# A linear-recurrence mixer, attention and a dense mixture of experts on eight cores: queries and keys copied out first, half 1's norm after half 0's exponential, rounded matmuls first, gates from Tanh, the tail in pairs

## The chip, the cores and the metric

The kernel runs on all eight cores of one Trainium2 chip. Each core takes 128 of the 1024 positions of eight sequences and writes its own part of the output; the cores exchange nothing. The metric is the device time in microseconds (us) of the slowest core.

## What is computed

The input x has 8 sequences of 1024 positions with 128 features. The reference does this:

```
# mixer (one layer of a linear recurrent unit)
u = x @ W_in + b_in                       # three parts: real, imaginary, skip
h_t = lam * h_(t-1) + gamma * (u_re + i u_im)   # a scan over the positions
out = h.re @ W_mid0 - h.im @ W_mid1 + b + u_skip
y = layernorm(gelu(out @ w1 + b1) @ w2 + b2 + out)
x1 = layernorm(x + y)
# attention over the 8 sequences at each position, 16 heads of 8, 4 key/value heads
q, k, v = split(layernorm(x1) @ qkv.T)
h2 = x1 + softmax(causal(q k / sqrt(8))) v @ proj.T
# mixture of experts, all 8 experts computed for every token
l = layernorm(h2)
gate = softmax(l @ router.T)              # the two largest of 8 are kept, unscaled
result = layernorm(h2 + sum_e gate_e * (gelu(l @ w1_e) @ w2_e) + x1)
```

The sequence index plays the part of time in the attention: position p of sequence s attends to position p of the sequences 0 to s.

## The kernel before

A core's 1024 tokens are eight tiles of 128 tokens, one for each sequence. They go in two halves, q = 0 (tiles 0 to 3) and q = 1 (tiles 4 to 7). Each half has four banks of PSUM: `bank[q][0]` and `[1]` (named `sums` in the profile) and `bank[q][2]` and `[3]` (named `rest`).

Each engine has one program, an order of calls written out by hand (lines 344 to 369 for POOL, 700 to 752 for DVE, 853 to 908 for ACT, 1052 to 1096 for PE). Engines wait for each other on semaphores that count up. An engine never skips a step whose wait isn't met, so the order on each of them matters as much as the work. SP only issues the loads, and at the end the four stores of two tiles each (lines 250 to 252).

In the first third of the time the recurrence's history is summed by matmuls (line 936, in float32). Then comes, for each half:

- **Norm of x1 and projection.** DVE takes the statistics (`stats_z`), POOL the reciprocal roots (`rstd_xh`, `rstd_x1`, with the power operation of line 288), ACT normalises four tiles (`normalise_xh`), PE transposes them, ACT copies the transposes out with weight and bias (`evac_ln`, line 777), PE projects them (line 989) into two banks of two tiles, and ACT copies each bank in two steps: queries and keys to `qk` (line 784), values, repeated for four heads, to `vx` (line 785).
- **Attention.** Products of queries and keys are elementwise work, shared out by sequence: POOL has sequences 0, 1, 4, 5, 6, DVE has 2, 3, 7 (`qk_product`, line 222). DVE sums them, takes the maximum and shifts, ACT takes the exponential (`exp_scores`), DVE scales, both make the products with the values (`pv_product`, line 232), DVE sums those (`values_sums`, line 614). PE transposes, ACT copies (`evac_att`), PE projects (line 999), DVE adds x1 (`residual`) and takes statistics.
- **Norm of h2.** POOL: root and shift (`rstd_xh2`). ACT: four tiles (`normalise_xh2`). PE: transposes. ACT: `evac_l2` writes the transposed norm twice, exactly (`l2T`) and rounded for the faster matmuls (`l2_high`). POOL subtracts (`split_l2`) and leaves `l2_low`, what the rounding lost.
- **Router and gates.** PE multiplies `l2T` by the router's 8 columns (`route`). DVE shifts by the maximum (`top_logit`), the exponential comes from ACT for half 0 and from POOL's power operation for half 1, DVE divides by the sum, picks two of eight and writes `gates` (`gate`).
- **Experts.** `expert_in(q, e)` makes two banks of hidden values, each by three passes of a 128x128 weight over 512 columns (low weight x high, high weight x low, high x high; lines 1023 to 1025). ACT applies Gelu. `expert_out(q, e)` is 16 float32 matmuls (line 1038) into bank 2 or 3. For experts 0 to 3 ACT multiplies by the gate (`weigh`) and POOL adds; for 4 to 7 DVE does both (`accumulate`, line 660). `expert_out(q, e)` waits until the result two experts back has been taken from its bank, which for e = 2 means the gates and `weigh(q, 0)`. PE's order is `expert_in(q, e + 1)` ahead of `expert_out(q, e)`. Half 1's attention and norm are woven in between half 0's experts.
- **Last norm.** `accumulate_last` adds expert 7 in two pairs of tiles, takes the statistics of all four tiles, POOL makes one root, and DVE normalises the four tiles (`normalise_out`); SP stores each pair.

Of the kernel before, what the change touches and what calls it, by code (L numbers as in the profile page):

```python
# [48 lines left out]
def build(nc, vecs_d, win_d, xT_d, xprev_d, mixw_d, x_d, attw_d, ew1_d, ew2_d, out_d):  # L49
    with ExitStack() as ctx:  # L50
# [19 lines left out]
        euler = sb("euler", P, HALF, NE)  # L70
# [43 lines left out]
        rt = sb("rt", P, 1, NS, NE)  # L114
# [56 lines left out]
        qkv_ps, qkv_done = sem("qkv_ps"), sem("qkv_done")  # L171
# [5 lines left out]
        varC, rstdC, xh2_done = sem("varC"), sem("rstdC"), sem("xh2_done")  # L177
        l2_ps, l2T_done, l2_high_done, l2_low_done = sem("l2_ps"), sem("l2T_done"), sem("l2_high_done"), sem("l2_low_done")
        logit_ps, lshift_done, gexp_done = sem("logit_ps"), sem("lshift_done"), sem("gexp_done")
# [12 lines left out]
        def half(q):  # L192
            return slice(HALF * q, HALF * q + HALF)

# [61 lines left out]
        def _(pool):  # L256
# [11 lines left out]
            g.memset(euler[:], math.e)  # L268
# [72 lines left out]
            def rstd_out(q):  # L341
                rstd(varD, rstdD, 4, var_eps[:, 3, :], q)
# [26 lines left out]
            rstd_out(1)  # L369

        @block.vector
        def _(dve):
# [167 lines left out]

            def stats_y(q):
# [25 lines left out]
            def scores_products(q):  # L567
                dve.wait_ge(qkv_done, 4 * q + 4)
# [34 lines left out]
            def values_products(q):  # L603
                dve.wait_ge(probs_done, q + 1)
                for s in DVE_S[q]:
                    last = pv_product(v, s)
                last.then_inc(pv_dve, 1)

            def values_sums(q):
                dve.wait_ge(pv_dve, q + 1)  # L610
                for s in (*DVE_S[q], *POOL_S[q]):
                    if s in POOL_S[q]:
                        dve.wait_ge(pv_pool, sum(map(len, POOL_S[:q])) + POOL_S[q].index(s) + 1)
                    last = v.tensor_reduce(att[:, q, cols(s)], values(s), AX.X, ALU.add)  # L614
                last.then_inc(att_done, 1)
# [533 lines left out]
```

## Time and profile before

| what | value |
|---|---|
| median of 3 runs | 152.52 us (151.62 to 152.6) |
| the profiled execution's own time | 152.51 us |
| its span, slowest core (core 2) | 150.7 us |
| spans of the eight cores | 147.5 to 150.7 us |
| PE busy | 119.3 us (79%) |
| DVE busy | 102.2 us (68%) |
| ACT busy | 62.2 us (41%) |
| POOL busy | 58.2 us (39%) |
| mean granted TensorE clock of core 2 | 0.861 |

The span runs from the first to the last instruction of the core. Busy shares are means over stages that differ much, so the timeline of a stage says more than they do. The granted clock is the share of TensorE's full speed (2.4 GHz) that the chip allows; 0.50 is 1.2 GHz. In the chain of waits PE has 62%, DVE 14%, ACT 7%, and 9% are time in which the engine waited for nothing that the profile shows.

### The profile page before, as it was taken

The numbers are of one execution on the slowest core, as the hardware profiler recorded it, in microseconds if no ns is written. First come the engines' busy times: TensorE is split into PE (matmuls) and PEld (weight loads), VectorE is DVE, ScalarE is ACT, GpSimd is POOL, SyncE is SP. The second block draws the span as 40 slices with busy tenths as digits, with TensorE's granted clock in tenths as the row PEclk, the third lists the DMA queues.
The fourth block names the chain that finished last, engine by engine and source line by source line (L and its number), as shares of the span: only waits on it lengthen the run. The fifth ranks groups of instructions, "written<-read, shape, count | busy, mean of one in ns | idle before, by whom it ended". The sixth has DMA issues, their size and how long they took to land.

```text
span 150.7 us, 1835 instructions; the slowest of 8 cores (147.5 to 150.7 us)
## 1 busy us (share of the span) xinstructions
PE 119.3 (79%) x558; PEld 85.1 (56%) x558; DVE 102.2 (68%) x337; ACT 62.2 (41%) x135; POOL 58.2 (39%) x59
## 2 busy tenths in 40 slices
PE   0693999999999974737260499999999999999920
PEld 0332444444444733726140388899999799999910
DVE  1899998079989996858989779943242286403472
ACT  3014122730003139377711855466945357653300
POOL 6000008910000027290994099653726906640011
PEclk9997589999999999555555558999999999999995
DMA  4999999300000000000000000000000000200002
GB/s 92 197 329 296 323 335 351 143 0 0 0 0 4 0 0 2 0 0 0 2 0 0 0 0 4 0 0 0 7 0 0 0 2 4 70 0 0 0 0 70
DMA packets 4041, 8.41 MB, mean 56 GB/s; under 512 B 448, under 2 KB 1472, under 8 KB 3776
## 3 DMA queue, kind: packets, MB, share of 16 engines
q1 hardware_dynamic: 4032, 8.31, 17.7%
q8 instruction: 4, 0.07, 0.2%
q14 instruction: 5, 0.04, 0.1%
HBM read 7.78 MB, written 0.52 MB: 55 GB/s over the span
## 4 chain that ended last, share of the span: by engine, by line
PE 62%; DVE 14%; issue 9%; ACT 7%; POOL 3%; DMA 2%; POOLq 1%; DVEq 0%; ACTq 0%
PE sums L936 17%; PE rest L1038 14%; PE sums L1023 5%; PE rest L952 5%; PE sums L1024 4%; PE sums L1025 4%; PE sums L999 2%; PE rest L989 2%; DMA vecs<-vecs_dram 2%; PE rest L959 1%; PE sums L976 1%; DVE etmp L395 1%; PE rest L944 1%; DVE scores L574 1%; DVE xprev L614 1%
## 5 line engine op out<-in xcount | busy, mean ns | idle before, releaser
L1038 PEld LDWEIGHTS rest<-ew,xprev 128*128 128x128 f32 x240 | 28.8, 192 | 1.0
L1038 PE MATMUL rest<-ew,xprev 128*128 128x128 f32 x240 | 29.1, 275 | 0.0
L288 POOL TENSOR_TENSOR rs<-var_eps,minus_half 128x4 f32<-128x4 f32 x10 | 10.1, 1011 | 47.5 <-DVE var_eps L539 47.5
L936 PE MATMUL sums<-xprev,tableT 128*128 128x512 f32 x56 | 27.4, 638 | 0.0
L847 ACT ACTIVATE xprev<-sums 128x512 f32<-128x512 f32 x32 | 18.3, 612 | 9.8 <-PE sums L1025 9.3
L660 DVE SCALAR_TENSOR_TENSOR z<-rest,gates,z 128x128 f32<-128x128 f32 x28 | 8.0, 345 | 16.4 <-PE rest L1038 16.3
L936 PEld LDWEIGHTS sums<-xprev,tableT 128*128 128x128 f32 x56 | 11.1, 208 | 11.4 <-issue 11.4
L1023 PE MATMUL sums<-l_high,ew_low 128*128 128x512 f32 x32 | 14.7, 459 | 0.2 <-POOL l_low L320 0.2
L315 POOL TENSOR_TENSOR z<-z,post 128x512 f32<-128x512 f32 x8 | 10.2, 1277 | 8.2 <-ACT post L839 8.1
L1024 PE MATMUL sums<-l_low,ew_high 128*128 128x512 f32 x32 | 13.3, 414 | 0.0
L1025 PE MATMUL sums<-l_high,ew_high 128*128 128x512 f32 x32 | 13.0, 408 | 0.0
L839 ACT ACTIVATE post<-rest,gates 128x128 f32<-128x128 f32 x32 | 9.2, 375 | 8.5 <-PE rest L1038 5.8
L507 DVE CUSTOM_DVE_ANT_0 post<-sums,win,drive 128x256 f32<-128x256 f32 x16 | 7.6, 540 | 5.6 <-PE sums L936 5.6
L277 POOL TENSOR_TENSOR drive<-prod 128x512 f32<-128x512 f32 x2 | 2.6, 1292 | 20.1 <-DVE prod L467 20.0
L918 PE MATMUL rest<-xT,win 128*128 128x512 f32 x8 | 6.0, 923 | 5.1 <-DMA xT<-xT_dram 5.1
L232 POOL TENSOR_TENSOR prod<-post,vx 128x128 f32<-128x128 f32 (+4 forms) x5 | 8.6, 1744 | 3.6 <-DVE post L601 3.6
L768 ACT ACTIVATE table<-rest,derived 128x512 f32<-128x512 f32 x2 | 1.4, 687 | 20.3 <-PE rest L952 20.3
L222 POOL TENSOR_TENSOR prod<-qk 128x128 f32<-128x128 f32 (+4 forms) x5 | 7.9, 1607 | 0.0
L1023 PEld LDWEIGHTS sums<-l_high,ew_low 128*128 128x128 f32 x32 | 6.4, 200 | 2.3 <-ACT xprev L847 1.2
L760 ACT ACTIVATE tableT<-sums 128x256 f32<-128x256 f32 x7 | 2.7, 383 | 11.6 <-PE sums L928 11.6
L1025 PEld LDWEIGHTS sums<-l_high,ew_high 128*128 128x128 f32 x32 | 6.4, 201 | 1.5
L989 PE MATMUL rest<-attw,state 128*128 128x192 f32 x16 | 5.9, 546 | 1.7 <-ACT state L777 1.7
(163 smaller groups left out, 216.7 us busy)
## 6 DMA issues: line engine op xcount, KB each, us to landing
xprev<-xprev_dram SPq DMA_DIRECT2D x14, 256.0 KB, 9.1
ew<-ew_dram SPq DMA_DIRECT2D x2, 1024.0 KB, 15.1
xT<-xT_dram SPq DMA_DIRECT2D x2, 256.0 KB, 4.4
x_in<-x_dram SPq DMA_DIRECT2D x1, 512.0 KB, 9.8
out<-z SPq DMA_DIRECT2D x4, 128.0 KB, 1.8
mixw<-mixw_dram SPq DMA_DIRECT2D x1, 384.0 KB, 8.8
win<-win_dram SPq DMA_DIRECT2D x1, 192.0 KB, 7.9
attw<-attw_dram SPq DMA_DIRECT2D x1, 164.0 KB, 11.5
```

The costliest lines, as they stand in the source:

```text
L232: return g.tensor_tensor(o, pr, v, ALU.mult)
L288: g.tensor_tensor(rs[:, n, half(q)], var[:, half(q)], minus_half[:], ALU.pow).then_inc(rstd_sem, 1)
L315: g.tensor_tensor(res[:, half(q), :], res[:, half(q), :], by_seq(weighed[:, q, e % 2, :]), ALU.add).then_inc(added, 1)
L660: return v.scalar_tensor_tensor(res[:, n, :], moe_bank(q, e, n)[:, cols(n)], gates[:, n, e:e + 1], res[:, n, :], ALU.mult, ALU.add)
L839: last = a.activation(weighed[:, q, e % 2, cols(n)], bank[q][2 + e % 2][:, cols(n)], ACT.Copy, scale=gates[:, n, e:e + 1])
L847: a.activation(hT[:, q, e % 2, f, :], bank[q][f], ACT.Gelu_apprx_tanh).then_inc(hT_done, 1)
L936: last = t.matmul(bank[q][part], tableT[:, j, part, :], xprev[:, q, j, :], start=(j == 0), stop=(j == NCH - 1))
L989: last = t.matmul(bank[q][2 + m][:, 256 * k:256 * k + QKV], lnT[:, q, cols(s)], qkv_w, start=True, stop=True)
L1023: t.matmul(bank[q][f], wl, l2_high[:, q, :], start=True, stop=False)
L1024: t.matmul(bank[q][f], wh, l2_low[:, q, :], start=False, stop=False)
L1025: t.matmul(bank[q][f], wh, l2_high[:, q, :], start=False, stop=True).then_inc(h_ps, 1)
L1038: last = t.matmul(moe_bank(q, e, n)[:, cols(n)], hT[:, q, e % 2, f, cols(n)], ew2[:, e, f, :], start=(f == 0), stop=(f == NF - 1))
```

## The change

- **ACT.** `evac_qkv` copies queries and keys of both banks first and then the values of both, under two semaphores, `qk_done` and `vx_done`; who makes products of queries and keys waits for the first alone. `exp_scores(0)` goes ahead of `evac_ln(1)`. `evac_l2` writes `l2_high` ahead of `l2T`. The table of `Gelu_apprx_tanh` is preloaded ahead of the gates' function, which is now Tanh for both halves, and `gelu_expert(0, 2)` goes ahead of `weigh(0, 0)`.
- **DVE.** `gate` makes the exponential from Tanh of half the argument: (1 + t) / (1 - t), three more small steps. The value sums signal one by one; the last three of half 1 now stand around `top_logit(0)` and `gate(0)`. DVE normalises two of half 0's four tiles of h2 (`normalise_xh2`), ahead of half 1's `scores_shift`.
- **POOL.** It loses the gates' power operation and the memset for it; `rstd_x1(1)` goes behind `qk_products(0)`; the last root is taken in two pairs.
- **PE.** `first_in` does expert 0's four passes over `l2_high` first and the two over `l2_low` last, in both halves. In half 0 `first_in` and `expert_in(0, 1)` go ahead of `route(0)`.
- **Tail.** Statistics, root and normalisation of the output go by pairs of tiles.

```diff
@@ POOL
             def qk_products(q):
-                pool.wait_ge(qkv_done, 4 * q + 4)
+                pool.wait_ge(qk_done, 2 * q + 2)
             def pv_products(q):
                 pool.wait_ge(probs_done, q + 1)
+                pool.wait_ge(vx_done, 2 * q + 2)
-            def exp_gates(q):
-                pool.wait_ge(lshift_done, q + 1)
-                g.tensor_tensor(rt[:, 0, half(q)], euler[:], rt[:, 0, half(q)], ALU.pow).then_inc(gexp_done, 1)
-            def rstd_out(q):
-                rstd(varD, rstdD, 4, var_eps[:, 3, :], q)
+            def rstd_out(q, pair):
+                t = pair_of(q, pair)
+                pool.wait_ge(varD, 2 * q + pair + 1)
+                g.tensor_tensor(rs[:, 4, t], var_eps[:, 3, t], minus_half[:, 0:2], ALU.pow).then_inc(rstdD, 1)
-            for q in range(2):
-                rstd_y(q)
-                rstd_xh(q)
-                rstd_x1(q)
+            rstd_y(0)
+            rstd_xh(0)
+            rstd_x1(0)
+            rstd_y(1)
+            rstd_xh(1)
             qk_products(0)
+            rstd_x1(1)
             pv_products(0)
-            exp_gates(1)
-            rstd_out(0)
+            rstd_out(0, 0)
+            rstd_out(0, 1)
@@ DVE
+            def stats_out(q, pair):
+                t = pair_of(q, pair)
+                for n in range(t.start, t.stop):
+                    last = v.bn_stats(st[:, 3, n, :], res[:, n, :])
+                link(last)
+                for n in range(t.start, t.stop):
+                    last = v.bn_aggr(moments[:, 3, n, :], st[:, 3, n, :])
+                link(last)
+                v.tensor_scalar(var_eps[:, 3, t], moments[:, 3, t, 1], EPS, None, ALU.add).then_inc(varD, 1)
+            def normalise_xh2():
+                dve.wait_ge(rstdC, 1)
+                for n in (0, 1):
+                    last = normalise_tile(xh2[:, 0, cols(n)], h2[:, 0, cols(n)], 2, 3, n)
+                last.then_inc(xh2_dve, 1)
-                dve.wait_ge(gexp_done, q + 1)
+                dve.wait_ge(tanh_done, q + 1)
+                link(v.tensor_scalar(one_less, half_tanh, -1.0, 1.0, ALU.mult, ALU.add))
+                link(v.reciprocal(one_less, one_less))
+                link(v.scalar_tensor_tensor(pr, half_tanh, 1.0, one_less, ALU.add, ALU.mult))
             scores_pool_sum(1, 2)
+            normalise_xh2()
             scores_shift(1)
             softmax(1)
+            values_products(1)
+            values_sum(1, 7)
             top_logit(0)
-            values_products(1)
+            values_sum(1, 4)
             gate(0)
-            values_sums(1)
+            values_sum(1, 5)
+            values_sum(1, 6)
             residual(1)
@@ ACT
-                    a.activation(qk[:, t, :], bk[:, :, 0:160], ACT.Copy).then_inc(qkv_done, 1)
+                    a.activation(qk[:, t, :], bk[:, :, 0:160], ACT.Copy).then_inc(qk_done, 1)
+                for m in range(2):
+                    ...
                     a.activation(vx[:, :, t]...).then_inc(vx_done, 1)
             def evac_l2(q):
+                a.activation(l2_high[:, q, :], ...).then_inc(l2_high_done, 1)
                 a.activation(l2T[:, q, :], ...).then_inc(l2T_done, 1)
-                a.activation(l2_high[:, q, :], ...).then_inc(l2_high_done, 1)
-                for n in tiles(q):
+                for n in (tiles(q) if q else (2, 3)):
                     last = normalise(xh2[:, q, cols(n)], h2[:, q, cols(n)], 3, 1, n)
+            def tanh_gates(q):
+                act.wait_ge(lshift_done, q + 1)
+                a.activation(rt[:, 0, half(q)], rt[:, 0, half(q)], ACT.Tanh, scale=0.5).then_inc(tanh_done, 1)
             normalise_xh(1)
+            exp_scores(0)
             evac_ln(1)
-            exp_scores(0)
             evac_l2(0)
-            exp_gates(0)
             preload(3, ACT.Gelu_apprx_tanh)
             gelu_expert(0, 0)
             gelu_expert(0, 1)
+            tanh_gates(0)
+            gelu_expert(0, 2)
             weigh(0, 0)
-            gelu_expert(0, 2)
             gelu_expert(0, 7)
+            tanh_gates(1)
@@ PE
+            def first_in(q):
+                pe.wait_ge(l2_high_done, q + 1)
+                pe.wait_ge(ew1_low_done, 1)
+                for f in range(NF):
+                    wh, wl = weights_in(0, f)
+                    t.matmul(bank[q][f], wl, l2_high[:, q, :], start=True, stop=False)
+                    t.matmul(bank[q][f], wh, l2_high[:, q, :], start=False, stop=False)
+                pe.wait_ge(l2_low_done, q + 1)
+                for f in range(NF):
+                    wh, wl = weights_in(0, f)
+                    t.matmul(bank[q][f], wh, l2_low[:, q, :], start=False, stop=True).then_inc(h_ps, 1)
             transpose_xh2(0)
+            first_in(0)
+            expert_in(0, 1)
             route(0)
-            experts(0, 0, 3)
+            expert_out(0, 0)
+            experts(0, 1, 3)
             experts(0, 7, NE)
+            first_in(1)
             experts(1, 0, NE)
```

## Rows read from the trace of the kernel before

**Rows 1.** The page: span and granted clock in 40 slices.

```profile
span 150.7 us, 1835 instructions; the slowest of 8 cores (147.5 to 150.7 us)
...
PEclk9997589999999999555555558999999999999995
```

**Rows 2.** Timeline, core 2, first attention: start, us, engine, line [idle before <-releaser].

```profile
65.77 1.18 DVE L222 TENSOR_TENSOR prod<-qk 128x384 f32<-128x384 f32 x2 [1.96 <-ACT vx L785]
...
68.33 0.78 ACT L777 ACTIVATE state<-sums,vecs 128x512 f32<-128x512 f32 x1 [1.21 <-PE sums L976]
...
69.60 0.42 ACT L791 ACTIVATE post<-post 128x256 f32<-128x256 f32 x1 [0.49 <-DVE post L592]
...
72.95 1.61 ACT L804 ACTIVATE x_in<-z,shifts,rs 128x128 f32<-128x128 f32 x4
...
75.91 0.60 ACT L795 ACTIVATE state<-sums 128x512 f32<-128x512 f32 x1 [1.35 <-PE sums L976]
```

**Rows 3.** Timeline, core 2, from the norm of h2 to the experts.

```profile
82.41 1.65 ACT L804 ACTIVATE xprev<-drive,shifts,rs 128x128 f32<-128x128 f32 x4 [5.91 <-POOL shifts L293]
...
84.28 0.63 ACT L791 ACTIVATE post<-post 128x512 f32<-128x512 f32 x1 [0.22 <-DVE post L592]
...
85.27 0.78 ACT L800 ACTIVATE xprev<-rest,vecs 128x512 f32<-128x512 f32 x1 [0.36 <-PE rest L976]
...
86.10 1.88 PE L1010 MATMUL rest<-attw,xprev 128*128 128x8 f32 x8 [0.87 <-ACT xprev L800]
...
88.18 0.80 PE L1023 MATMUL sums<-l_high,ew_low 128*128 128x512 f32 x1 [0.20 <-POOL l_low L320]
```

**Rows 4.** Timeline, core 2, half 0's first experts.

```profile
88.72 1.28 ACT L764 ACT_TABLE_LOAD   x1
...
90.12 0.58 ACT L847 ACTIVATE xprev<-sums 128x512 f32<-128x512 f32 x1
...
91.24 1.48 DVE L648 TENSOR_TENSOR ranked<-rt 128x32 f32<-128x32 f32 x1
...
92.69 1.95 PE L1038 MATMUL rest<-ew,xprev 128*128 128x128 f32 x16
...
94.72 1.30 POOL L308 TENSOR_TENSOR z<-x_in,drive 128x512 f32<-128x512 f32 x1
...
96.16 1.14 ACT L839 ACTIVATE post<-rest,gates 128x128 f32<-128x128 f32 x4 [2.68 <-DVE gates L656]
...
99.33 1.95 PE L1038 MATMUL rest<-ew,xprev 128*128 128x128 f32 x16
```

**Rows 5.** Stretches: busy us of each engine, granted clock, DMA; core 2, core 1.

```profile
62.00:88.18 26.18, 12.97 (x44) 10.37 (x44) 20.76 (x51) 13.37 (x30) 14.64 (x15) 0.50 0.00 0
88.18:91.70 3.52, 3.52 (x8) 2.67 (x9) 3.42 (x6) 2.75 (x5) 3.52 (x2) 0.50 0.00 0
...
84.04:90.10 6.06, 6.06 (x16) 4.72 (x17) 5.89 (x11) 3.92 (x7) 6.06 (x3) 0.50 0.00 0
```

**Rows 6.** Timeline, core 2, half 1's gates and first experts; the last, chain of waits.

```profile
115.44 5.45 POOL L324 TENSOR_TENSOR rt<-euler,rt 128x32 f32<-128x32 f32 x1
...
119.19 1.30 ACT L847 ACTIVATE xprev<-sums 128x512 f32<-128x512 f32 x2 [4.15 <-PE sums L1025]
...
119.85 0.50 PE L1023 MATMUL sums<-l_high,ew_low 128*128 128x512 f32 x1
...
122.89 0.19 DVE L656 TENSOR_TENSOR gates<-ranked,losers 128x32 f32<-128x32 f32 x1
...
124.21 0.23 PE sums L1024
```

**Rows 7.** Timeline, core 2, after the last matmul.

```profile
145.68 0.38 DVE L533 BATCH_NORM_AGGREGATE moments<-st 128x2 f32<-128x6 f32 x4
...
146.34 1.02 POOL L288 TENSOR_TENSOR rs<-var_eps,minus_half 128x4 f32<-128x4 f32 x1 [11.03 <-DVE var_eps L539]
147.40 1.12 DVE L565 TENSOR_SCALAR z<-z,moments,rs 128x128 f32<-128x128 f32 x4 [1.13 <-POOL rs L288]
```

More of the change, by code:

```diff
@@ L193, in half, with pair_of @@
             return slice(HALF * q, HALF * q + HALF)
+        def pair_of(q, pair):
+            return slice(HALF * q + 2 * pair, HALF * q + 2 * pair + 2)
         def cols(n):
@@ L364, in _ @@
             split_l2(1)
-            exp_gates(1)
-            rstd_out(0)
+            rstd_out(0, 0)
+            rstd_out(0, 1)
             for e in range(ACT_E):
                 add_weighed(1, e)
-            rstd_out(1)
+            rstd_out(1, 0)
+            rstd_out(1, 1)
         @block.vector
@@ L604, in values_products @@
                 dve.wait_ge(probs_done, q + 1)
+                dve.wait_ge(vx_done, 2 * q + 2)
                 for s in DVE_S[q]:
@@ L607, in values_products, with values_sum @@
                 last.then_inc(pv_dve, 1)
[L609 to L615, printed above, removed]
+            def values_sum(q, s):
+                if s in POOL_S[q]:
+                    dve.wait_ge(pv_pool, sum(map(len, POOL_S[:q])) + POOL_S[q].index(s) + 1)
+                else:
+                    dve.wait_ge(pv_dve, q + 1)
+                v.tensor_reduce(att[:, q, cols(s)], values(s), AX.X, ALU.add).then_inc(att_done, 1)
             def residual(q):
@@ L641, in per_tile @@
                     return a.unsqueeze(2).to_broadcast([P, HALF, NE])
-                pr = rt[:, 0, t]
+                half_tanh, one_less, pr = (rt[:, n, t] for n in range(3))
                 total, inv = (rt1[:, n, t] for n in (1, 2))
-                dve.wait_ge(gexp_done, q + 1)
+                dve.wait_ge(tanh_done, q + 1)
+                link(v.tensor_scalar(one_less, half_tanh, -1.0, 1.0, ALU.mult, ALU.add))
+                link(v.reciprocal(one_less, one_less))
+                link(v.scalar_tensor_tensor(pr, half_tanh, 1.0, one_less, ALU.add, ALU.mult))
                 link(v.tensor_reduce(total, pr, AX.X, ALU.add))
@@ L682, in accumulate_last @@
                     dve.wait_ge(acc_done, ACC * (q + 1) - 1 + pair)
-                    for n in ts:
-                        last = v.bn_stats(st[:, 3, n, :], res[:, n, :])
-                link(last)
-                finish_stats(3, q, varD)
+                    stats_out(q, pair)
             def normalise_out(q):
-                dve.wait_ge(rstdD, q + 1)
-                for n in tiles(q):
-                    last = normalise_tile(res[:, n, :], res[:, n, :], 3, 4, n)
-                    if n % 2:
-                        last.then_inc(y_done, 1)
+                for pair in range(2):
+                    dve.wait_ge(rstdD, 2 * q + pair + 1)
+                    t = pair_of(q, pair)
+                    for n in range(t.start, t.stop):
+                        last = normalise_tile(res[:, n, :], res[:, n, :], 3, 4, n)
+                    last.then_inc(y_done, 1)
             def mixer_biases():
@@ L727, in _ @@
             values_products(0)
-            values_sums(0)
+            for s in (2, 3, 0, 1):
+                values_sum(0, s)
             scores_products(1)
@@ L799, in evac_l2 @@
                 act.wait_ge(l2_ps, q + 1)
+                a.activation(l2_high[:, q, :], bank[q][2], ACT.Identity, bias=vec("l2b"), scale=vec("l2w")).then_inc(l2_high_done, 1)
                 a.activation(l2T[:, q, :], bank[q][2], ACT.Identity, bias=vec("l2b"), scale=vec("l2w")).then_inc(l2T_done, 1)
-                a.activation(l2_high[:, q, :], bank[q][2], ACT.Identity, bias=vec("l2b"), scale=vec("l2w")).then_inc(l2_high_done, 1)
             def normalise(dst, src, n_rs, n_shift, n):
@@ L822, in normalise_xh2 @@
                 act.wait_ge(shiftC, q + 1)
-                for n in tiles(q):
+                for n in (tiles(q) if q else (2, 3)):
                     last = normalise(xh2[:, q, cols(n)], h2[:, q, cols(n)], 3, 1, n)
                 last.then_inc(xh2_done, 1)
-            def exp_gates(q):
+            def tanh_gates(q):
                 act.wait_ge(lshift_done, q + 1)
-                a.activation(rt[:, 0, half(q)], rt[:, 0, half(q)], ACT.Exp).then_inc(gexp_done, 1)
+                a.activation(rt[:, 0, half(q)], rt[:, 0, half(q)], ACT.Tanh, scale=0.5).then_inc(tanh_done, 1)
             def weigh(q, e):
```

32 lines of the change are left out of this document (14 added, 18 removed).

## The prediction

> **What bounds the kernel now.** I read the page first: span 150.7 us on core 2, and a TensorE clock that is granted in full except in three stretches, of which the longest covers slices 17 to 24 of 40, some 60 to 90 us [rows 1]. Its own time was 152.51, 1.8 above the span and beside the median of 152.52, so what the span gains or loses I add to 152.5.
>
> Then the timeline from the middle on, which has two parts. From 61 to 88 us the engines hand one small tile round: normalise on ACT, transpose and project on PE, scores, softmax and values on DVE and POOL [rows 2, 3]. PE is busy for 12.97 of 26.18 us there, and the clock stays at half [rows 5]. From 88.18 almost to the end PE runs the sixteen experts nearly without a break. So two things count: when the experts' matmuls begin and how soon they get the full clock; and what is left behind the last one [rows 7]. The second half of attention lies beside the first half's experts.
>
> **The change part by part.**
>
> *Queries and keys first.* DVE's products waited for the second copy of values [rows 2]. Copying both q/k tiles first releases them at 65.25 in place of 65.77, so the first scores, softmax and values come 0.52 earlier: scores are shifted at 69.04, the exponential runs 69.08 to 69.50, the value sums end at 74.18. POOL starts 1.1 earlier because one reciprocal root is moved behind its products; nobody waits for that.
>
> *Exponential ahead of the second half's transposed norm.* In before the order cost nothing (norm 68.33 to 69.11, exponential 69.60 [rows 2]). Now the norm could start at 68.7 but goes after the exponential, at 69.40, 1.07 later than it did. PE's second projection follows it, 1.1 later; so does the second q/k copy, which now starts at 73.2, and behind both value copies the four x1 normalisations (1.61, from 72.95 before) run from 74.33 to 75.9. The copy of the transposed attention is the next on ACT: 75.87, against 75.91 [rows 2]. The 0.5 gained on DVE is gone: ACT's queue is what is late next. Where a core's projections run at full clock, up to 0.5 survives.
>
> *Norm of h2 split.* Four tiles take ACT 1.65 [rows 3]. Two on each engine end at 83.35 in place of 84.07. DVE pays two of four tiles that take 1.12 [rows 7], about 0.56, ahead of the second half's maximum. So its second exponential goes from 84.28 to 84.80, and ACT has it in front of the transposed norm, whose transposes are ready at 84.5. The copy thus starts at 85.33; it was 85.27. Gain again zero.
>
> *Rounded passes first.* Now the rounded copy comes first and ends at 86.10. Four of the six matmuls of expert 0 need only that: they start at 86.15 in place of 88.18 [rows 3], 2.03 earlier. POOL's low part still ends at 88.20, so the last two start at 88.25. Expert 1 needs expert 0's first Gelu: its last low pass lasts to 88.25 + 0.80 (the time of the first matmul after a pause [rows 3]), Gelu takes 0.58 [rows 4], so 89.72. It takes 2.7 at half clock, to 92.45. Then the router's eight matmuls, which had run for 1.88 in the time PE waited for POOL [rows 3], stand in PE's queue: 1.8 at half clock. expert_out(0, 0) starts at 94.2; it was 92.69 [rows 4]. If the clock rises where it did, expert 1 ends at 92.05, the router takes half as long, and this gives 92.9. So the early start is all paid back by two waits (0.2 and 0.5) and the router.
>
> *The clock.* Before, the full clock came back 3.5 us after 88.18 on core 2, and 6.1 us after the first expert matmul on core 1, with PE busy throughout at 0.50; the router's eight-column matmuls just ahead did not shorten that [rows 5]. Broken work did not bring it back (26.18 us at 0.50 [rows 5]). In the new order PE's runs of wide matmuls are 1.9, 0.9 and 2.7 us, and then 1.8 of eight-column ones. I bound the return: at the old 91.7, or 3.5 to 6.1 after the next unbroken run begins at 94.2, that is 97.7 to 100.3. I take 97.7, this core's own delay. Expert matmuls cost 0.43 to 0.44 at half clock (8 in 3.52 [rows 5]) and 0.23 at full [rows 6]: in 3.5 us at half PE loses 1.6. From expert_out(0, 0) to expert_out(0, 2) it needs 6.64 at full clock (92.69 to 99.33 [rows 4]), so the latter starts at 94.2 + 6.64 + 1.6 = 102.4: **+3.1** (at 100.3: +4.3; at the old place: see the first rival). The Trainium skill (TensorE: Matmul & The Clock Gate, on what is actually happening) says that the default state is the throttled one and that activity releases it; by that rule too a break in the work is what this change risks.
>
> *Gates from Tanh.* Half 0: Tanh for Exp on ACT (0.23 each), and three more small DVE steps (tensor_scalar, reciprocal, scalar_tensor_tensor). Some of DVE's steps with their operands in SBUF wait for POOL's running instruction: L648 took 1.48 for 32 columns beside POOL's products [rows 4]. I take it that the first and the third new step do so too. POOL's products end at 94.9 (94.75 before), its base sum 1.30 later [rows 4] at 96.2, and from the probabilities to the gates took 2.2 in the other half (120.9 to 123.08 [rows 6]): gates at 98.4, and 99.0 if the router is late; it was 96.07. The weighing takes 1.14 [rows 4], so expert_out(0, 2) can start from 99.65. In my sum PE comes later than that; in the first rival it is what ends last. Half 1: POOL's 5.45 power [rows 6] goes, and frees DVE and POOL; but DVE then idled 6 us before its next need, so nothing. Memset and semaphores: nothing.
>
> *Half 1's first expert.* Nothing hides here: expert 1's first matmul started at 119.85 on expert 0's Gelu [rows 6]. With the low passes last, the first bank is complete two matmuls later, 2 x 0.23: **+0.5**.
>
> *Tail in pairs.* Pair 0's aggregation (half of 0.38 [rows 7]), variance and their links, some 0.5, now stand ahead of pair 1's adds, and pair 1 aggregates two tiles less (-0.19): its variance is ready 0.3 later. Its root takes 0.70 (1.02 for 4 columns [rows 7], 5.45 for 32 [rows 6]: 0.16 a column) or, if two cost as much as four, 1.02; then 0.56 of the 1.12 of normalising is behind it [rows 7]. Sum 0.3 - 0.3 - 0.5 = **-0.5** (-0.2 at least).
>
> Sum: 3.1 + 0.5 - 0.5 = +3.1 us on 152.5, and I drop a tenth for the earlier value sums: 155.5.
>
> **The rivals.**
>
> First, **the clock comes back as early as before** (or a little earlier), because the pauses are short enough. Expert_out(0, 0) is ready at 92.9, expert_out(0, 2) at 99.5, and the gates hold it to 99.65: +0.3, +0.5 and -0.5 make +0.3, 152.8; on cores whose clock came 6 us late the gates are no later and a gain of 0.4 is possible: 151.9. For it: the pauses make only 0.7 of the 5.6 us up to 91.7, while the stage that stayed at half clock was idle half the time. Against it: core 1, which at the same state needed 6.1 us without any pause. This is the not-slower side, and it decides if the clock is up by about 93. Chance 0.40.
>
> Second, **the clock rises earlier and the small gains survive**: 0.5 through ACT's queue, 0.6 of h2, and full clock by 89, before the router, which saves 0.9 more. That is -2.0 ahead of the second half; with +0.5 and -0.5 it makes 150.5. Against it: two ACT queues as worked out, and POOL's products, which hold the gates. Chance 0.08.
>
> Third, **Tanh has to load a table**: a load takes 1.28 [rows 4]. Two per half put Gelu and gates 2.6 later; added to the first rival +2.5, so 155.4. No row shows a Tanh. The Trainium skill (ScalarE: Activation LUTs, on table sets) lists tanh with the exp and the sigmoid set and keeps Gelu's tanh approximation apart, with 2.7 us a switch; by it the sum would be 5 us more on ACT in each half. Chance 0.04.
>
> **How the numbers follow.** The late clock 0.48, the first rival 0.40, the second 0.08, the third 0.04. Predicted 155.5, the late clock with this core's delay; its own range is 154.0 (no core as far behind as core 2, as perhaps in the run of 151.62) to 156.8 (the clock back at 100.3). For 8 in 10 I go from 151.9 to 156.8. About 1%, 1.5 us, is what can be told from no change: slower 0.50, same 0.41, faster 0.09.
>
> **What would show it.** Right: granted clock 0.50 until after 97 on several cores, the router's matmuls after expert 1's, PE's first expert matmul at 86.2 (relative to the same first projection), expert 1 waiting for Gelu in both halves, Gelu loaded by 88.3, the copy of transposed attention at 75.9 still behind x1. Wrong: full clock before 93; expert_out(0, 2) released by the weighing; a table load beside Tanh; or any middle stage more than 0.5 earlier than here.

## The result, and the profile after

The changed kernel took **154.99 us**, the median of 4 runs (154.59 to 155.07), beside 152.56 for the kernel before in the same session (4 runs, 151.62 to 152.75). The ratio is 1.0166, 95% interval 1.0121 to 1.0211: slower by 1.7%. The profiled execution took 154.96, 1.8 above its span. In the later sessions many executions of every kernel, before included, had two to six cores at a granted clock of 0.8125 for about 60 us and took 158 to 168 us; the times below leave these out, and where no other execution is left, single cores that kept their clock are compared.

The page of after, its head and the first entries of the chain (before: [rows 1]):

```profile
span 153.2 us, 1850 instructions; the slowest of 8 cores (148.6 to 153.2 us)
...
PEclk9999599999999997555555555799999999999998
...
PE 68%; DVE 15%; ACT 8%; issue 3%; POOL 2%; DMA 1%; POOLq 1%; DVEq 0%
```

The stretch at half clock now ends in slice 26 of 40, not 25. But the cores of after are not alike. Its list of cores (span, mean granted clock):

```profile
core 0: 148.6 us, clock 0.883
core 1: 153.2 us, clock 0.862
core 2: 148.8 us, clock 0.903
...
core 4: 151.3 us, clock 0.882
...
core 6: 151.8 us, clock 0.883
core 7: 149.3 us, clock 0.903
```

Cores 1, 4 and 6 are the long ones, and 1 sets the time. The timeline of after, core 1, around the first experts (start, duration, engine, line; compare [rows 3, 4]):

```profile
83.54 0.63 ACT L819 ACTIVATE post<-post 128x512 f32<-128x512 f32 x1 [1.38 <-DVE post L605]
84.89 0.79 PE L1052 MATMUL sums<-l_high,ew_low 128*128 128x512 f32 x1 [1.47 <-ACT l_high L828]
85.51 0.69 DVE L614 TENSOR_TENSOR post<-post,srec 128x512 f32<-128x512 f32 x1
85.53 1.28 ACT L789 ACT_TABLE_LOAD   x1
85.59 1.75 POOL L322 TENSOR_TENSOR l_low<-xprev,l_high 128x512 fp32r<-128x512 f32 x1 [4.39 <-ACT xprev L829]
87.38 1.22 PE L1057 MATMUL sums<-l_low,ew_high 128*128 128x512 f32 x2 [0.42 <-POOL l_low L322]
88.87 0.79 PE L1063 MATMUL sums<-l_high,ew_low 128*128 128x512 f32 x1 [0.26 <-ACT xprev L875]
91.59 1.71 PE L1040 MATMUL rest<-attw,xprev 128*128 128x8 f32 x8
93.15 3.76 PE L1078 MATMUL rest<-ew,xprev 128*128 128x128 f32 x16
93.79 0.23 ACT L857 ACTIVATE rt<-rt 128x32 f32<-128x32 f32 x1 [1.36 <-DVE rt L652]
97.83 0.19 DVE L678 TENSOR_TENSOR gates<-ranked,losers 128x32 f32<-128x32 f32 x1
101.52 1.95 PE L1078 MATMUL rest<-ew,xprev 128*128 128x128 f32 x16
```

The lines show PE's two pauses (before L1057 and before L1063), the router (L1040) behind expert 1, a Tanh (L857) of 0.23 with no table load beside it, and gates ready (L678) 3.5 us before expert_out(0, 2) at 101.52, which starts without idle time before it: what it came late for is PE's own work. The same core by stretches (length, busy time and count of PE, PEld, DVE, ACT, POOL; then the granted clock):

```profile
84.89:88.87 3.98, 3.30 (x7) 1.67 (x7) 3.84 (x4) 2.76 (x5) 3.28 (x2) 0.50 0.00 0
88.87:93.15 4.28, 4.28 (x14) 3.70 (x15) 0.80 (x1) 1.63 (x3) 4.28 (x3) 0.50 0.02 4
93.15:97.27 4.12, 4.12 (x19) 4.02 (x20) 3.63 (x16) 0.23 (x1) 2.02 (x2) 0.50 0.00 0
97.27:101.52 4.25, 4.25 (x28) 3.79 (x27) 2.57 (x10) 3.41 (x11) 1.26 (x1) 1.00 0.00 0
```

The full clock came 12.4 us after the first expert matmul; before it came 3.6 to 6.1 after it, on all eight cores. And core 7 of the changed kernel, where it came after 6.0 (timeline):

```profile
83.60 0.79 PE L1052 MATMUL sums<-l_high,ew_low 128*128 128x512 f32 x1 [1.48 <-ACT l_high L828]
89.99 0.95 PE L1040 MATMUL rest<-attw,xprev 128*128 128x8 f32 x8
92.04 0.68 DVE L665 TENSOR_SCALAR rt<-rt 128x32 f32<-128x32 f32 x1
93.14 0.84 DVE L667 SCALAR_TENSOR_TENSOR rt<-rt 128x32 f32<-128x32 f32 x1
95.99 0.19 DVE L678 TENSOR_TENSOR gates<-ranked,losers 128x32 f32<-128x32 f32 x1
97.56 0.68 PE L1078 MATMUL rest<-ew,xprev 128*128 128x128 f32 x4 [0.18 <-ACT post L867]
```

The router takes half as long, and expert_out(0, 2) waits for the weighing: this core went the way of the first rival. Every core by the same marks, from the trace (us; 45.3 stands for the two cores of before with 4 us at 0.8125 there):

| stretch | before, 8 cores | forecast | after, full clock early (5 cores) | after, late (3 cores) |
|---|---|---|---|---|
| first projection of attention to first expert matmul | 25.2-26.4 | 24.3 | 22.9-24.4 | 24.0-24.4 |
| first expert matmul to full clock | 3.6-6.1 | 11.5 (to 14.1) | 6.0-7.2 | 11.9-12.6 |
| first expert matmul to expert_out(0, 0) | 4.5-5.3 | 8.05 | 7.2-7.75 | 8.27 |
| expert_out(0, 0) to (0, 2) | 6.3-6.7 | 8.2 | 6.45-6.8 | 8.2-8.5 |
| expert_out(0, 2) to the last matmul | 44.7 (45.3) | +0.5 | 45.5-45.6 | 45.5 |
| last matmul to the end | 6.6-6.7 | -0.5 | 6.1-6.3 | 6.1-6.3 |

For the cores that set the time the sum is: from the first projection to expert_out(0, 2) 37.51 (core 2 before) against 41.04 (core 1 after), **+3.53**; then **+0.79** up to the last matmul, then **-0.54** behind it; and core 2 of before had reached its first projection at 61.82, core 1 of after at 60.48, **-1.34**. Together +2.44, the difference of the spans. The late clock is not all of the +3.53: four of the five early cores need 13.96 from the first expert matmul to expert_out(0, 2), with the gates last (the fifth 14.2), and core 1 needs 16.63. With 13.96 core 1 would still be 0.86 behind core 2 of before; 2.67 is the clock's.

### The profile page after: what moved, and what is told of

The parts are those of the page before. It is cut to its first block, busy times and chain, and to the rows that moved or that the text cites. A ratio compares the mean times of both kernels' runs of the same rounds, so it can differ in the third digit from the quotient of the medians.

```text
span 153.2 us, 1850 instructions; the slowest of 8 cores (148.6 to 153.2 us)
## 1 busy us (share of the span) xinstructions
PE 120.2 (78%) x558; PEld 86.2 (56%) x558; DVE 101.1 (66%) x347; ACT 61.7 (40%) x134; POOL 54.6 (36%) x59
## 4 chain that ended last, share of the span: by engine, by line
PE 68%; DVE 15%; ACT 8%; issue 3%; POOL 2%; DMA 1%; POOLq 1%; DVEq 0%
PE rest L1078 18%; PE sums L965 17%; PE sums L1063 5%; PE rest L981 4%; PE sums L1064 4%; PE sums L1065 4%; PE rest L1018 4%; DVE scores L587 2%; PE sums L1028 2%; PE rest L1040 2%; PE rest L988 1%; DVE etmp L398 1%; DMA vecs<-vecs_dram 1%; DVE z L682 1%; POOL l_low L322 1%
## 5 line engine op out<-in xcount | busy, mean ns | idle before, releaser
L1078 PE MATMUL rest<-ew,xprev 128*128 128x128 f32 x240 | 30.9, 285 | 0.0
L1078 PEld LDWEIGHTS rest<-ew,xprev 128*128 128x128 f32 x240 | 30.4, 201 | 0.9
L965 PE MATMUL sums<-xprev,tableT 128*128 128x512 f32 x56 | 26.6, 622 | 0.0
L289 POOL TENSOR_TENSOR rs<-var_eps,minus_half 128x4 f32<-128x4 f32 x8 | 8.1, 1010 | 30.2 <-DVE var_eps L542 30.2
L317 POOL TENSOR_TENSOR z<-z,post 128x512 f32<-128x512 f32 x8 | 10.3, 1282 | 14.2 <-ACT post L867 13.8
L1063 PE MATMUL sums<-l_high,ew_low 128*128 128x512 f32 x28 | 13.0, 466 | 0.7 <-ACT xprev L875 0.7
L1064 PE MATMUL sums<-l_low,ew_high 128*128 128x512 f32 x28 | 11.5, 411 | 0.0
L1065 PE MATMUL sums<-l_high,ew_high 128*128 128x512 f32 x28 | 11.4, 409 | 0.0
L342 POOL TENSOR_TENSOR rs<-var_eps,minus_half 128x2 f32<-128x2 f32 x4 | 2.9, 716 | 18.8 <-DVE var_eps L552 18.8
L947 PE MATMUL rest<-xT,win 128*128 128x512 f32 x8 | 5.1, 795 | 5.7 <-DMA xT<-xT_dram 5.7
L1063 PEld LDWEIGHTS sums<-l_high,ew_low 128*128 128x128 f32 x28 | 5.7, 203 | 2.5 <-ACT xprev L875 1.9
```

The lines of the kernel that those rows point to most:

```text
L317: g.tensor_tensor(res[:, half(q), :], res[:, half(q), :], by_seq(weighed[:, q, e % 2, :]), ALU.add).then_inc(added, 1)
L965: last = t.matmul(bank[q][part], tableT[:, j, part, :], xprev[:, q, j, :], start=(j == 0), stop=(j == NCH - 1))
L1063: t.matmul(bank[q][f], wl, l2_high[:, q, :], start=True, stop=False)
L1064: t.matmul(bank[q][f], wh, l2_low[:, q, :], start=False, stop=False)
L1065: t.matmul(bank[q][f], wh, l2_high[:, q, :], start=False, stop=True).then_inc(h_ps, 1)
L1078: last = t.matmul(moe_bank(q, e, n)[:, cols(n)], hT[:, q, e % 2, f, cols(n)], ew2[:, e, f, :], start=(f == 0), stop=(f == NF - 1))
```

## The experiments

The theory: the pauses before L1057 and L1063 and the broken run of wide matmuls delay the full clock, and the new order of half 1 and the gates cost less. The main rival: the clock is not at fault, and the order itself, with its router in between, costs the time.

**a_passes_old**: the changed kernel with the passes, the router's place and the order of the two copies as before, in both halves.

```diff
+            def old_in(q):
...
+                    t.matmul(bank[q][f], wl, l2_high[:, q, :], start=True, stop=False)
+                    t.matmul(bank[q][f], wh, l2_low[:, q, :], start=False, stop=False)
+                    t.matmul(bank[q][f], wh, l2_high[:, q, :], start=False, stop=True).then_inc(h_ps, 1)
@@ ACT
-                a.activation(l2_high[:, q, :], bank[q][2], ACT.Identity, bias=vec("l2b"), scale=vec("l2w")).then_inc(l2_high_done, 1)
...
+                a.activation(l2_high[:, q, :], bank[q][2], ACT.Identity, bias=vec("l2b"), scale=vec("l2w")).then_inc(l2_high_done, 1)
@@ PE
-            first_in(0)
-            expert_in(0, 1)
             route(0)
+            old_in(0)
+            expert_in(0, 1)
@@ half 1
-            first_in(1)
+            old_in(1)
```

> The changed kernel with the passes, the router and the two copies of the transposed norm put back as before, in both halves; all other parts of the change stay. Theory (the late clock): PE's expert work is unbroken again from its first matmul, the full clock comes 3.5 to 6 us after it on every core, and nothing waits for Gelu at 120: 152.5 - 0.5 (tail) = 152.0, and 2.5 to 3 us less than the changed kernel. Rival (the gates and the shifted queues of ACT and DVE cost the time, not the order on PE): 154.5 or more.

This run and the next three were made in another session than the changed kernel's 154.99. The kernel before took 152.35 and 154.59 there in the two executions that can be compared, so the argument goes by the stretches in the traces, and not by differences of times.

Measured: 152.53 (median), 152.53 in the profiled execution. The clock is back 2.9 to 6.0 us after the first expert matmul on all eight cores, expert_out(0, 2) to the last matmul is 44.7 to 44.8, the end stays at 6.1 to 6.3. So the loss lies in what this kernel undoes. The half microsecond of the tail does not show in its time, since on its slowest core, 3, the first expert matmul comes 26.90 after the projection, where core 2 of before had 26.36 (two further terms cancel: attention reached 0.83 earlier, and 0.84 more up to expert_out(0, 2), where the clock rose after 6.0 and not 3.6). The timeline of core 3 shows most of the 0.54:

```profile
86.16 1.67 POOL L322 TENSOR_TENSOR l_low<-xprev,l_high 128x512 fp32r<-128x512 f32 x1 [4.45 <-ACT l_high L829]
...
86.03 0.69 DVE L614 TENSOR_TENSOR post<-post,srec 128x512 f32<-128x512 f32 x1
```

POOL's `l_low` takes 1.67, not 1.27, when DVE's scaling L614 has just started.

**a_half1_old**: the changed kernel with the order of the passes as before in half 1 alone.

```diff
-            first_in(1)
+            old_in(1)
```

> The changed kernel with expert 0's six passes of half 1 alone in their old order. Both theories: PE's first matmul of half 1's expert 1 comes 0.5 us earlier relative to expert 0's; 154.5. If the wait for Gelu there is hidden after all: 155.0.

Measured: 154.76 profiled, 155.33 the median of four. Expert_out(0, 2) to the last matmul is 45.08 to 45.11 on the six cores with no stretch at 0.8125, 0.45 less than after; the full clock came late (11.4 to 12.5) on six of eight. So half 1's first expert costs 0.45; the 0.35 that stay are told below. In the time of the whole it doesn't show: the late clock decides, and two cores had 15 us at 0.8125 besides.

**a_fillers**: the changed kernel with two matmuls, of 256 and 512 columns, whose results nobody reads, in PE's two pauses.

```diff
+            def filler(n):
+                t.matmul(bank[1][3][:, 0:n], ew1_high[:, 0, 0:P], l2_high[:, 0, 0:n], start=True, stop=True)
@@ first_in
+                if q == 0:
+                    filler(256)
...
+            pe.wait_ge(vx_done, HALF)
             first_in(0)
+            filler(512)
             expert_in(0, 1)
```

The added wait is for the bank that the fillers write.

> The changed kernel with two more matmuls whose result nobody reads, in a bank that is free then: 256 columns while PE waits for the low part, 512 columns while it waits for the first Gelu. They add work and take no wait away. Theory (the pauses delay the clock): PE is busy without a break from its first expert matmul to the router, 6.3 us, so every core has the full clock by the router; the gates then hold expert_out(0, 2), and the time is 152.5 to 153.2, 2 us less than the changed kernel. Rival (the clock is late for the router's sake alone, or by chance): the pauses don't matter, two or three cores still have the full clock only after 95, and the time is 155.0 to 155.5.

Measured: 154.06 (median of four, 153.00 to 154.86), 154.83 profiled. The clock is back after 4.1 to 6.0 us on **all eight** cores, where the same kernel without them had 11.9 to 12.6 on three. By stretches, core 1:

```profile
85.41:89.51 4.10, 3.91 (x9) 2.46 (x10) 4.00 (x4) 2.87 (x5) 3.46 (x2) 0.50 0.00 0
89.51:91.71 2.20, 2.20 (x15) 1.94 (x15) 0.62 (x1) 1.46 (x3) 2.20 (x2) 1.00 0.04 7
91.71:99.32 7.61, 6.56 (x47) 5.75 (x46) 7.09 (x25) 2.71 (x9) 4.05 (x4) 1.00 0.00 0
```

PE is busy for 3.91 of 4.10 us where after had 3.30 of 3.98, and the order and the router are the same. The rival falls as far as the late cores go: the same work in the same order, with the pauses filled, gets its clock back. From the first expert matmul to expert_out(0, 2) it takes 13.9 in place of 16.6; PE idles for 1.05 of the last stretch, as the gates, 12.5 after the first expert matmul, now hold it. That 13.9 is also what the early cores of after need (13.96 to 14.2), against 11.2 to 12.0 before: this part of the cost is the order's and the gates', and fillers do not take it back. The forecast of the time, 2 us less, is not shown: in the profiled execution four cores spent 15 us at 0.8125 late in the kernel (47.5 to 47.9 for 45.6 there).

**a_router_late**: the router behind expert_out(0, 0); the pauses stay.

```diff
             first_in(0)
             expert_in(0, 1)
-            route(0)
             expert_out(0, 0)
+            route(0)
```

> The changed kernel with the router one step later on PE, behind expert_out(0, 0). Theory (an unbroken run of wide matmuls brings the clock back, eight-column ones do not): the run that begins with expert 1 now goes on through expert_out(0, 0), so the full clock comes 3.5 to 6 us after it, at 92 to 94 on the slowest core in place of 97; the logits come 2 to 3 us later, the gates 1.5 to 3 later, and hold expert_out(0, 2) by up to 2 us: 153.5 to 155. Rival (the router's columns count like others): the clock comes when it did, and the later gates add up to 1: 155 to 156.

Measured: 154.94 (median of three, and profiled). The clock is back at 8.1 to 9.3 on all eight cores, on none at 11.9. None had it at 6.0 to 7.2 either, and that is not the edit's doing, since PE's order is that of after up to 6.7 us after the first expert matmul, and four of the five early cores of after had the clock by 6.2: these eight are to be set beside the late cores. By stretches, core 1:

```profile
83.21:87.20 3.99, 3.31 (x7) 1.68 (x7) 3.85 (x4) 2.77 (x5) 3.29 (x2) 0.50 0.00 0
87.20:89.91 2.71, 2.71 (x7) 2.13 (x7) 0.79 (x1) 1.02 (x2) 2.71 (x2) 0.50 0.03 6
89.91:92.13 2.22, 2.22 (x12) 2.22 (x11) 0.00 (x0) 0.60 (x1) 2.22 (x2) 0.50 0.00 0
92.13:99.17 7.04, 6.25 (x43) 5.40 (x43) 5.08 (x25) 2.71 (x9) 1.44 (x3) 1.00 0.00 0
```

and the timeline of the same core at the end of the last stretch:

```profile
99.17 1.02 PE L1078 MATMUL rest<-ew,xprev 128*128 128x128 f32 x7 [0.80 <-ACT post L867]
```

The first stretch is that of after (3.31 of 3.99), and behind it the wide matmuls run on: the clock comes 4.93 after 87.20. In after, core 1, the router's eight-column matmuls cut the run, and the clock came 4.12 after 93.15. So the pauses alone put the clock off to 8.1 to 9.3, and with the router in the run it was 11.9 to 12.6 where it was late; with the pauses filled the clock was up before the router began, on all eight cores. The gates, now 14.2 to 14.8 after the first expert matmul, hold expert_out(0, 2) by 0.80 and take the gain back.

**b_tail_only**: the kernel before with the tail in pairs alone, as in the diff of the change.

```diff
@@ POOL
...
-            rstd_out(1)
+            rstd_out(1, 0)
+            rstd_out(1, 1)
```

> The kernel before with one part of the change alone: statistics, root and normalisation of the output in pairs of tiles. Theory (the prediction's term): from the last matmul to the end it takes 0.5 us less (0.2 at least), measured in the trace of each core; the time about 0.4 us less than the kernel before. Rival (pair 0's steps stand ahead of pair 1's adds and eat it all): no difference there, under 0.1.

Measured: 152.06, one execution; the kernel before took 151.09 to 152.76 in four there, so the time alone shows nothing. Last matmul to the end 6.12 to 6.24 on seven cores (6.78 on one) against 6.57 to 6.70: -0.45. The timeline of core 5, POOL and DVE:

```profile
145.25 0.71 POOL L347 TENSOR_TENSOR rs<-var_eps,minus_half 128x2 f32<-128x2 f32 x1 [9.87 <-DVE var_eps L556]
146.76 0.72 POOL L347 TENSOR_TENSOR rs<-var_eps,minus_half 128x2 f32<-128x2 f32 x1 [0.81 <-DVE var_eps L556]
...
147.52 0.60 DVE L582 TENSOR_SCALAR z<-z,moments,rs 128x128 f32<-128x128 f32 x2 [0.33 <-POOL rs L347]
```

A root of two columns takes 0.72 (four: 1.02 [rows 7]), and 0.60 of normalising stands behind it, in place of 1.12.

**c_att_first**: a_passes_old with ACT's copy of the transposed attention ahead of the four x1 normalisations of half 1.

```diff
-            normalise_x1(1)
             evac_att(0)
+            normalise_x1(1)
```

> The kernel with the passes put back as before (a_passes_old), and ACT copies half 0's transposed attention ahead of normalising x1 of half 1. Theory (ACT's queue eats the 0.5 us that the earlier value sums gain): that copy now starts 0.5 us earlier relative to the first projection's start, and the experts 0.4 to 0.5 earlier: 152.1 against 152.5 for a_passes_old. Rival (something else is late there too, DVE's residual or POOL's products): under 0.1 at the experts' start.

Measured: 149.55 to 151.32 in five executions (a sixth took 151.90), ratio to the kernel before **0.987, interval 0.979 to 0.995**: it beats the kernel before. The changed kernel did not run beside it. ACT in the timeline of a_passes_old, core 3, with the first projection at 60.99:

```profile
73.81 1.60 ACT L832 ACTIVATE x_in<-z,shifts,rs 128x128 f32<-128x128 f32 x4
75.31 0.58 ACT L823 ACTIVATE state<-sums 128x512 f32<-128x512 f32 x1
```

and of c_att_first, core 6, with the first projection at 60.47:

```profile
72.41 1.11 ACT L813 ACTIVATE vx<-rest 128x256 f32<-128x256 f32 x2
74.28 0.60 ACT L823 ACTIVATE state<-sums 128x512 f32<-128x512 f32 x1 [0.77 <-PE sums L1005]
74.78 1.64 ACT L832 ACTIVATE x_in<-z,shifts,rs 128x128 f32<-128x128 f32 x4
```

The copy no longer waits behind x1 but for PE's transposes, and where a_passes_old has six cores at 26.7 to 26.9 from the projection to the first expert matmul, the longest four here have 26.3 to 26.5: some -0.45. That is the gain of "queries and keys first" which the prediction said ACT's queue eats. The traces account for a part of the ratio only: from the first projection to expert_out(0, 2) the cores need 36.4 to 38.0 (37.2 to 38.0 before), and the end is 0.2 to 0.5 shorter. The latest first projection is at 60.5 here and was at 61.8 in the trace of before, where nothing was changed; how much of the 2.0 us is such a draw stays open. On the slowest cores of the two traces it is everything: core 6 here needs 37.94 to expert_out(0, 2) where core 2 of before needed 37.51, and its end is 0.36 shorter. So what the traces explain, at most 0.5 us or 0.3%, lies short of the interval, and 1.3% less by its edits is measured but not accounted for.

**c_warm**: a_passes_old with 16 matmuls of 512 columns, whose results nobody reads, in PE's idle time ahead of the experts.

```diff
+            pe.wait_ge(ew1_high_done, 1)
+            pe.wait_ge(vx_done, HALF)
+            filler(6)
+            pe.wait_ge(varC, 1)
+            filler(3)
+            pe.wait_ge(rstdC, 1)
+            filler(2)
...
+            filler(4)
...
+            filler(1)
```

> a_passes_old with 16 wide matmuls more whose result nobody reads, in the time in which PE waits between half 0's attention projection and its first expert (11 ahead of the norm's transposes, 4 behind them, 1 behind the router). Theory (the clock follows what PE does): the full clock is there at or within 2 us of the first expert matmul on most cores, in place of 3.5 to 6; expert_out(0, 0) comes 1.5 to 2.5 us earlier; 150.5 to 151.5. Rival (more work in the queue delays the real matmuls as much, or the clock does not rise for it): 152.5 to 153.5.

Measured: 150.87, the one execution left. The fillers brought the full clock to all eight cores ahead of the experts. On cores 0 and 4 it stayed; on the other six it fell again between 0.9 before and 0.9 after the first expert matmul, and came back 3.0 to 6.0 after it, as without. Core 0 (the second stretch is from its first expert matmul to expert_out(0, 0)):

```profile
74.00:86.67 12.67, 8.77 (x36) 6.28 (x37) 11.36 (x24) 5.00 (x9) 7.18 (x6) 0.87 0.01 1
86.67:89.82 3.15, 3.15 (x13) 2.21 (x14) 3.00 (x5) 1.70 (x3) 3.15 (x2) 1.00 0.00 0
89.82:97.52 7.70, 6.48 (x46) 5.67 (x44) 6.80 (x23) 3.30 (x11) 4.80 (x4) 1.00 0.00 0
```

and its timeline at expert_out(0, 2):

```profile
97.52 1.24 PE L1093 MATMUL rest<-ew,xprev 128*128 128x128 f32 x9 [1.22 <-ACT post L867]
```

Expert_out(0, 0) comes after 3.15 in place of 4.4 to 5.3, and 1.2 us of that gain is idle time ahead of expert_out(0, 2) again: the gates are the next bound. From the first expert matmul to expert_out(0, 2) it takes 10.85 on these two cores and 11.5 to 12.0 on the other six. So full clock at the experts' start can be had, though not surely, and with the gates as late as this it brings 0.65 at the least. With one execution the time is no verdict.

**c_both**: the edits of c_att_first and c_warm together.

> c_att_first and c_warm together. If both theories hold: 150.0 to 151.0, the sum of both gains. If the earlier transposed attention meets something late: as c_warm.

No execution is left for a time; the cores that kept their clock have spans of 146.6 to 148.5. No verdict.

**d_after**: the changed kernel once more, with no edit.

> The changed kernel itself again, beside the three below on one chip. Theory: 154.6 to 155.1 as measured, out of about 3.4 us by the late clock on its slowest cores, 0.8 in half 1 and -0.45 in the tail.

Measured: 154.71 profiled, and the clock back 11.2 to 12.4 after the first expert matmul on **seven** of eight cores (6.0 on core 4). Which cores go which way changes from run to run: 1 and 6 were late in both profiles, and 4 was late in the first and the only early one here.

**d_no_split**: c_att_first without the split of the norm of h2 (ACT normalises all four tiles).

```diff
@@ DVE
-            normalise_xh2()
@@ ACT
-                for n in (tiles(q) if q else (2, 3)):
+                for n in tiles(q):
```

> c_att_first with the norm of h2 undivided again: ACT normalises all four tiles, DVE none. Theory (the split makes DVE's last softmax step, which has two SBUF operands, start just ahead of POOL's subtraction of the low part and hold it for 0.4 us): POOL's subtraction takes 1.27 again in place of 1.67, and from the first projection to the first expert matmul it takes 0.4 to 0.5 us less than in c_att_first: 150.0 or a little more. Rival (the split itself pays 0.7 at the transposes, and the order of the exponential on ACT takes only part of it back): the experts begin no earlier, or later by up to 0.6.

Measured on the four cores that kept their clock: projection to first expert matmul 25.9 to 26.15 on three and 24.98 on one, where c_att_first had 26.3 to 26.5 on four and 24.95 to 25.9 on the others. At the upper end, which the slowest cores have, the split costs 0.33. Core 4:

```profile
83.60 1.26 POOL L322 TENSOR_TENSOR l_low<-xprev,l_high 128x512 fp32r<-128x512 f32 x1 [4.54 <-ACT l_high L822]
```

1.26 in place of 1.67: DVE's scaling no longer meets it.

**d_exp_half0**: c_att_first with half 0's gates from the exponential, in their places of before on ACT and DVE.

```diff
-                a.activation(rt[:, 0, half(q)], rt[:, 0, half(q)], ACT.Tanh, scale=0.5).then_inc(tanh_done, 1)
+                a.activation(rt[:, 0, half(q)], rt[:, 0, half(q)], ACT.Tanh if q else ACT.Exp, scale=0.5 if q else 1.0).then_inc(tanh_done, 1)
...
@@ DVE
+            top_logit(0)
             values_products(1)
+            gate(0)
@@ ACT
             evac_l2(0)
+            tanh_gates(0)
             preload(3, ACT.Gelu_apprx_tanh)
...
+            weigh(0, 0)
             gelu_expert(0, 2)
```

> c_att_first with half 0's gates from the exponential, ahead of the Gelu table, and DVE's order of before there; half 1 keeps Tanh. Theory (three more steps, two of which wait for POOL, and the later top_logit make the gates late): the gates are ready 7.9 us after the first expert matmul in place of 10.1; where the full clock comes early, expert_out(0, 2) follows expert_out(0, 0) by 6.6 in place of 7.0; nothing on the slowest core, whose clock comes late: the same time as c_att_first within 0.3. Rival (the gates hold the slowest core too): 0.5 less.

Measured: gates 6.65 after the first expert matmul (7.9 forecast), against 10.1; where the clock comes early, expert_out(0, 0) to (0, 2) takes 6.32 to 6.34 in place of 7.0. One execution is left, 151.83, beside 151.76 for the kernel before there, so no gain of the whole is shown.

**d_best**: the edits of d_no_split and d_exp_half0 together.

> d_no_split and d_exp_half0 together: what is left of the change is queries and keys first, the exponential first, the value sums one by one, Tanh in half 1, the tail in pairs; and ACT copies the transposed attention ahead of x1. If both theories hold: 149.5 to 150.5, 2 us less than the kernel before.

No execution is left for a time. On the two cores that kept their clock, expert_out(0, 0) to (0, 2) took 6.63 and 6.32, with gates at 7.9, and the first expert matmul came 25.05 and 26.14 after the projection; that it beats c_att_first is not shown.

## Why the prediction was right or wrong, step by step

- **Queries and keys first.** As worked out. The copy of the transposed attention comes 14.3 after the projection (before 14.1 [rows 2]), right behind the x1 normalisations, and c_att_first shows that this queue alone held it.
- **The norm of h2 split.** ACT's part as worked out: the rounded copy starts 23.6 after the projection (forecast 23.5). The step that failed is the term for POOL's `l_low`, taken over from before at 1.27: it took 1.75 on all cores. DVE's softmax scaling L614 comes 1.97 behind the exponential (83.54 to 85.51 above); from the prediction's 84.80 that is 86.8, just ahead of its subtraction at 86.9. It never set the two side by side: it let DVE wait for POOL, not POOL for DVE. The Trainium skill (SBUF — State Buffer, on SBUF's two separate sides) says that a DVE instruction with two SBUF inputs and a GpSimd instruction that reads SBUF lock each other out, and that the first to start keeps the ports; 1.75 beside L614 and 1.26 without it agree.
- **Rounded passes.** The first expert matmul came 24.4 after the projection (24.33 forecast), with two pauses behind it (0.42 and 0.26; forecast 0.2 and 0.5). The passes over `l2_low` began 26.90 after the projection (26.43 forecast), as `l_low` was longer; expert 1 and the router took 4.28 in place of 4.5, and expert_out(0, 0) began 8.26 after the first expert matmul (8.05 forecast).
- **The clock.** Where it was late, the mechanism held: it rose 4.12 after expert_out(0, 0) began on core 1 (forecast 3.5, at most 6.1), and a_fillers and a_passes_old took the delay away. But the prediction treated it as one event for all cores. It was a draw for each: three of eight late here, seven of eight in d_after, and the others, as the first rival had it, back at 6.0 to 7.2. So its signs of being right and of being wrong stand in one trace. The slowest core sets the time, so a few late ones suffice, and a chance of 0.48 beside 0.40 left that out. What decides a core's draw no run here shows. The Trainium skill (TensorE: Matmul & The Clock Gate, on what is actually happening) calls the point of the rise run-variable for one and the same kernel; three late cores and then seven agree.
- **Gates from Tanh.** 13.1 after the first expert matmul late (12.9 forecast), 12.55 early (12.3 forecast). Two of the new steps did wait for POOL on early cores (0.68, 0.84), one on late ones (0.82). In the early case the gates held expert_out(0, 2) on four of the five cores, as the first rival said, but at 13.96 after the first expert matmul and not 13.5. Every core has four table loads in both kernels and none beside Tanh, so the third rival falls.
- **Half 1's first expert.** The step mis-sized: +0.79 measured, +0.5 forecast. The Gelu wait was 0.45, and its undoing gave 0.45. The rest is a wait that the prediction didn't see. Core 1 of after:

```profile
115.47 0.77 ACT L829 ACTIVATE xprev<-rest,vecs 128x512 f32<-128x512 f32 x1
...
115.75 0.40 PE L1065 MATMUL sums<-l_high,ew_high 128*128 128x512 f32 x1
116.29 1.06 PE L1040 MATMUL rest<-attw,xprev 128*128 128x8 f32 x8
...
122.22 1.09 ACT L875 ACTIVATE xprev<-sums 128x512 f32<-128x512 f32 x2 [4.15 <-PE sums L1057]
122.87 0.50 PE L1063 MATMUL sums<-l_high,ew_low 128*128 128x512 f32 x1 [0.45 <-ACT xprev L875]
```

  `l2T` is now the second copy and ends at 116.24; half 1's router stands in the old place and starts right behind it, some 0.3 after PE could have. Undoing only `first_in(1)` left these 0.35; undoing the copy order too took them (44.75).
- **Tail in pairs.** -0.54 on the slowest core, -0.45 alone; -0.5 forecast.
- **The sum.** 155.5 forecast, 154.96 in the profiled execution. The terms came to +3.53, +0.79 and -0.54, 0.7 more than forecast, and -1.34 came from a place where nothing was forecast: the slowest core of before also was the latest to reach attention (61.82, the others 58.8 to 59.6), and core 1 of after reached it at 60.48. So the number is nearer than its steps, and that is luck.

## What to carry to other kernels

Wide matmuls that start earlier but in pieces can cost more clock than they win time: price the granted clock as a term, and fill the pauses or leave the work in one run. On eight cores a delay that each core draws for itself meets one of them nearly always: it met three, six and seven of eight here. And an early start pays only if every queue behind it is rearranged too: here the copy that PE waits for had to be moved ahead of four normalisations that were not urgent, and a step moved to DVE met POOL's next one.

## What the runs showed of the hardware that was not expected

- The same kernel in one execution has cores that get the full clock 6.0 to 7.2 us after their first expert matmul and cores that get it 11.2 to 12.6 after it, and none between (24 cores of after, d_after and a_half1_old).
- Two matmuls of 0.41 and 0.63 us in the pauses were enough to bring all eight cores to 4.1 to 6.0.
- A DVE instruction of 0.69 us that begins just ahead makes POOL's subtraction 0.4 to 0.5 longer.
- A third level of the granted clock, 0.8125, comes in stretches of about 4 to 6, 15 and 60 us, mostly on two cores of a die at a time. A stretch of 15 us costs 1.9 us and more from expert_out(0, 2) to the last matmul (47.5 to 47.9 for 45.6); on core 6 of d_no_split it lasts from 92.04 to 152.2 and the same part takes 52.4 in place of 44.75. It came in the kernel before as well, so it says nothing of the change.
